# Full attention on one core: 64-row tiles for every score, and ScalarE's units in three banks of their own

## The chip, the cores and the metric

The program runs on one core of a Trainium2 chip. The metric is the device time of one execution, in microseconds (us); lower is better. The kernel before ran three times: 2509.73 us in the median, from 2497.12 to 2515.42.

PE is TensorE's matmuls and PEld its weight loads, DVE is VectorE, ACT is ScalarE, POOL is GpSimd, SP is SyncE.

## What is computed

Two layers, each an attention and a mixture of experts. The change touches only the attention of the second layer (all tokens of a batch see each other). Cut to that:

```python
# x: 4 batches x 1024 tokens x 128; 16 heads of 8
def proj(W, b):
    return (x @ W + b).reshape(B, T, NUM_HEADS, HEAD_DIM).transpose(0, 2, 1, 3)
q = _rope(proj(Wq, bq))
k = _rope(proj(Wk, bk))
v = proj(Wv, bv)
scores = jnp.einsum('bhqd,bhkd->bhqk', q, k) / jnp.sqrt(HEAD_DIM)
attn = jax.nn.softmax(scores, axis=-1)
ctx = jnp.einsum('bhqk,bhkd->bhqd', attn, v)
return ctx.transpose(0, 2, 1, 3).reshape(B, T, D_MODEL) @ Wo + bo
```

## The kernel before

The stages follow one another: first layer's normalization and routing, its banded attention, its experts, the same again for the second layer with `full_attention` (L893) as attention, and a last combination. Each stage is one program for each engine, and semaphores tie the engines together.

`full_attention` works through 4 batches with 4 groups of 4 heads each, so through 16 phases (`phase`, k). A head has 32 rows of the partitions ("strips"): three copies of its 8 dimensions, split into a high and a low part, and two rows, HI and LO, through which the negative maximum of a query's scores goes into the matmul. The scores are computed twice. The first time they have queries in the partitions and serve only for the maximum (`first_scores`, L1130, a "maximum unit": two heads, 512 keys each, into two banks; `seek_max`, L1249, reduces them on DVE). The second time they have keys in the partitions (`second_scores`, L1178), the maximum already subtracted; ACT takes the exponential into `probT` (L1343), and `weigh` (L1191) multiplies it with the values into the sums of bank 7 ("context" in the prediction: four heads in four 32-column tiles).

A phase has 16 steps. The order in a step is written out by hand in PE's `phase` (L1203): a maximum unit of the next phase, three second scores, the second maximum unit, the context of the step before, the extra units (`units[2:]`), the fourth second score. The extra units are the turned sums (`turn_sums`, L1148, in steps 2 and 10, divided by `divide`, L1274), the turned maximum in step 14 (`turn_max`, L1141 and L1267, which adds it to `qm`), the strips of the phase after next in steps 11 and 12 (`spread_strips`, L1122, there ahead of the first maximum unit), and once in each batch the rotated projections (`rotate`, L1109 and L1231, in steps 1 to 4 of one phase), the values (L1115), the turned context (L1154) and the output projection (L1161).

The eight PSUM banks are shared out so: banks 0 to 3 are a ring of two slots of two banks, through which all units but the second scores go, in one order for all engines (`Ring`, L981). PE may fill a slot once the unit two before it is emptied, by DVE or (strips) by ACT. Banks 4 to 6 take the second scores in turn: a score may start when the exponential three before it is done (L1186). Bank 7 has the sums.

In the first scores a head is a tile of 32 rows, and the two matmuls of a unit use two different strips of rows. In the second scores a head is a tile of 128 rows: POOL's `pad` (L1071) makes four copies of the keys from `ks`, each with zeros outside one head's strip, so that all four heads' `qm` can be multiplied with each. ACT's `keep_strips` (L1308) copies a strip unit of 1024 columns at once, the keys with a one added in rows HI and LO.

The first phase is preceded by a part (`begin`) that rotates, projects, spreads two phases' strips and seeks all 32 maximum units of the first phase. The last phase seeks no maxima. A loop of three rounds (`program`, L1016) holds four phases in each round.

Of the kernel before, what the change touches and what calls it, by code (L numbers as in the profile page):

```python
# [10 lines left out]
B, S, D = 4, 1024, 128  # L11
# [881 lines left out]
def full_attention(nc, x, xnT, w, biases, cos, sin, spread, strip, wo, ident, scatter, sb, ps, sem, alone):  # L893
# [15 lines left out]
    qs, ks, qm = (sb("a1_" + n, [P, 2, S], F32R) for n in ("qs", "ks", "qm"))  # L909
    padded = sb("a1_padded", [P, 2, GH, S], F32R)  # L910
# [7 lines left out]
    xnb_ready, ring_full, dve_free, act_free = sem("a1_xnb_ready"), sem("a1_ring_full"), sem("a1_dve_free"), sem("a1_act_free")  # L918
    rope_step, rolled_ready, high_ready, split_ready = (sem("a1_rope_step"), sem("a1_rolled_ready"), sem("a1_high_ready"),
                                                       sem("a1_split_ready"))  # L920
    v_zeroed, spread_ready = sem("a1_v_zeroed"), sem("a1_spread_ready")
    max_joined, padded_ready, scored, exped = sem("a1_max_joined"), sem("a1_padded_ready"), sem("a1_scored"), sem("a1_exped")
# [4 lines left out]
    SPREAD_AT = 11  # L927

    def strip_rows(i):

        return slice(i * SH, (i + 1) * SH)
# [10 lines left out]
    def first_units():  # L942
        return ([("rotate", 0, kind, c) for kind in range(2) for c in range(NQC)] + [("values", 0)]
                + [("spread", k, kind) for k in range(2) for kind in range(2)] + [("max", 0, n) for n in range(NMAX)]
                + turning(0, False))

    def phase_units(k, last=False):
# [10 lines left out]
        if k == G:  # L958
            at[0].append(("values", 1))
            at[3].append(("turn_ctx",))  # L960
            at[4].append(("out", 0))
            at[5].append(("out", 1))
        if not (last and k + 2 >= G):
            for kind in range(2):
                at[SPREAD_AT + kind].insert(0, ("spread", k + 2, kind))
# [4 lines left out]

    def flat(units):
        return sum(units, [])

    LAST_UNITS = [("sums", G - 1, 1), ("turn_ctx",), ("out", 0), ("out", 1)]
    BEFORE_LOOP = first_units() + flat(phase_units(0))
    IN_LOOP = flat(sum((phase_units(k) for k in range(1, G + 1)), []))
    N_LOOP, A_LOOP = len(IN_LOOP), sum(u[0] == "spread" for u in IN_LOOP)
    D_LOOP = N_LOOP - A_LOOP
    assert N_LOOP % 2 == 0 and [u[0] for u in BEFORE_LOOP[-2:]] == [u[0] for u in IN_LOOP[-2:]]

    class Ring:  # L981


        def __init__(self, b, n=0, counts=(0, 0), freed=(), at=None):
            self.b, self.n, self.counts, self.freed, self.at = b, n, list(counts), list(freed), dict(at or {})

        def again(self, b):
            return Ring(b, self.n, self.counts, self.freed, self.at)

        def take(self, unit):  # L990

            by_act = unit[0] == "spread"
            self.counts[by_act] += 1
            self.at[unit] = (by_act, self.counts[by_act])
            self.freed.append(self.at[unit])
            self.n += 1
            return self.n - 1

        def full(self, n):
            return ONE + self.b * N_LOOP + n + 1  # L1000

        def free(self, engine, mark):

            by_act, count = mark
            if by_act:
                engine.wait_ge(act_free, ONE + self.b * A_LOOP + count)
            else:
                engine.wait_ge(dve_free, ONE + self.b * D_LOOP + count)

        def wait_done(self, engine, unit):  # L1010
            self.free(engine, self.at[unit])
# [3 lines left out]

    def program(engine, begin, phase, end):  # L1016

        ring = Ring(0)
        begin(ring)
        phase(ring, 0, 0)  # L1020
        with engine.Fori(0, B - 1) as b:
            inner = ring.again(b)
            for k in range(1, G + 1):
                phase(inner, b, k)
        ring = ring.again(B - 1)
        for k in range(1, G):
            phase(ring, B - 1, k, True)
# [501 lines left out]
```

## Time and profile before

| | us |
|---|---|
| three runs, median (lowest to highest) | 2509.73 (2497.12 to 2515.42) |
| the profiled execution, its own time | 2496.01 |
| its span, first to last instruction | 2494.3 |
| mean granted TensorE clock, of full speed | 0.933 |
| PE busy | 2130.8 (85%) |
| PEld busy | 1254.6 (50%) |
| DVE busy | 1548.9 (62%) |
| ACT busy | 1281.7 (51%) |
| POOL busy | 758.0 (30%) |

The busy times are sums over the whole span and so an average over stages with different limits. The second attention runs from about 1300 to 2296 us of the span. In it the order of single instructions tells more than the sums: PE works through one list without reordering it, so the distance of two starts is what the earlier one costs PE. Durations of matmuls overlap and their ends are modelled; starts are what to read.

### The profile page before, as it was taken

The numbers are of one execution on the slowest core, as the hardware profiler recorded it, in microseconds if no ns is written. First come the engines' busy times: TensorE is split into PE (matmuls) and PEld (weight loads), VectorE is DVE, ScalarE is ACT, GpSimd is POOL, SyncE is SP. The second block draws the span as 40 slices with busy tenths as digits, with TensorE's granted clock in tenths as the row PEclk, the third lists the DMA queues.
The fourth block names the chain that finished last, engine by engine and source line by source line (L and its number), as shares of the span: only waits on it lengthen the run. The fifth ranks groups of instructions, "written<-read, shape, count | busy, mean of one in ns | idle before, by whom it ended". The sixth has DMA issues, their size and how long they took to land. (4 is left out here: it accounts for less than half of the span.)

```text
span 2494.3 us, 44727 instructions
## 1 busy us (share of the span) xinstructions
PE 2130.8 (85%) x12912; PEld 1254.6 (50%) x12913; DVE 1548.9 (62%) x3346; ACT 1281.7 (51%) x3047; POOL 758.0 (30%) x688
## 2 busy tenths in 40 slices
PE   4699989989999979997126999999999999996991
PEld 3366666666676656664123444434443444332671
DVE  5587768767777742222547777767777777761331
ACT  1255555545555545564000666656666666665440
POOL 0343433334343401111736033223231313110115
PEclk9999999999999989998556999989999999998995
DMA  8000000000000011111200000000000000001112
GB/s 260 26 16 16 28 20 16 16 17 27 21 16 16 18 51 39 39 39 44 72 13 9 1 1 1 7 5 1 1 9 2 1 1 9 1 1 66 43 46 73
DMA packets 53802, 67.99 MB, mean 27 GB/s; under 512 B 9313, under 2 KB 42977, under 8 KB 52962
## 3 DMA queue, kind: packets, MB, share of 16 engines
q1 hardware_dynamic: 43618, 45.03, 5.6%
q0 software_dynamic: 9984, 20.47, 2.7%
q8 instruction: 104, 1.70, 0.3%
q14 instruction: 96, 0.79, 0.1%
HBM read 41.35 MB, written 24.12 MB: 26 GB/s over the span
## 5 line engine op out<-in xcount | busy, mean ns | idle before, releaser
L1343 ACT ACTIVATE a_probT<-ps 128x512 f32<-128x512 f32 x1024 | 558.0, 599 | 344.5 <-PE ps L1188 344.2
L1251 DVE TENSOR_REDUCE a_halfmax<-ps 128x2 f32<-128x1024 f32 x512 | 616.2, 1222 | 175.9 <-PE ps L1137 158.9
L1188 PE MATMUL ps<-a_qm,a_padded 128*128 128x512 f32 x1024 | 378.8, 451 | 5.1 <-ACT a_probT L1343 5.1
L1078 POOL TENSOR_SCALAR a_padded<-a_ks,strip 128x1024 fp32r<-128x1024 f32 x64 | 180.9, 2842 | 594.0 <-PE ps L1188 588.9
L1188 PEld LDWEIGHTS ps<-a_qm,a_padded 128*128 128x128 f32 x1024 | 176.1, 189 | 235.1 <-ACT a_probT L1343 155.1
L1137 PE MATMUL ps<-a_ks,a_qs 32*128 32x512 f32 x1024 | 268.1, 519 | 26.2 <-DVE a_halfmax L1251 11.7
L357 PE MATMUL ps<-a_xnb,a_w_qk 128*128 128x512 f32 x512 | 254.0, 621 | 35.2 <-DMA a_w_qk<-in_qkv 19.5
L1199 PE MATMUL ps<-a_probT,a_vaug 128*32 128x512 f32 x2048 | 276.4, 612 | 0.7 <-ACT a_probT L1343 0.7
L316 POOL TENSOR_TENSOR a_qk<-a_rope 128x512 f32<-128x512 f32 x128 | 163.2, 1287 | 357.7 <-DVE a_rope L450 356.7
L535 ACT ACTIVATE a_prob<-a_masked,a_negmax 128x256 f32<-128x256 f32 (+1 forms) x512 | 247.0, 486 | 14.6 <-DVE a_negmax L467 14.6
L805 POOL DMA_DIRECT2D rows_out<-e_y x120 | 64.7, 540 | 474.6 <-DVE e_y L890 435.9
L1137 PEld LDWEIGHTS ps<-a_ks,a_qs 32*128 32x128 f32 x1024 | 98.8, 190 | 217.2 <-issue 100.1
L544 ACT COPY a_probT<-ps 128x512 f32<-128x512 f32 x112 | 65.6, 586 | 251.7 <-PE ps L390 251.7
L467 DVE CUSTOM_DVE_ANT_0 a_masked<-ps,mask 128x256 f32<-128x256 f32 (+1 forms) x512 | 177.0, 400 | 10.5 <-PE ps L380 10.5
L885 DVE TENSOR_TENSOR e_h<-e_act_out,ps 128x512 f32<-128x512 f32 x76 | 52.3, 688 | 191.2 <-ACT e_act_out L858 191.2
L357 PEld LDWEIGHTS ps<-a_xnb,a_w_qk 128*128 128x128 f32 x512 | 89.6, 195 | 111.6 <-issue 68.2
L390 PE MATMUL ps<-ident,a_prob 128*128 128x128 f32 x960 | 127.3, 274 | 15.0 <-ACT a_prob L535 15.0
L410 PE MATMUL ps<-a_probT,a_v 128*64 128x128 f32 x1920 | 137.5, 285 | 0.0
L479 DVE COPY a_probT<-ps 128x512 f32<-128x512 f32 (+1 forms) x128 | 83.7, 654 | 79.6 <-PE ps L390 79.5
L838 PE MATMUL ps<-down,e_hT 128*128 x960 | 127.2, 276 | 0.0
L390 PEld LDWEIGHTS ps<-ident,a_prob 128*128 128x128 f32 x960 | 109.1, 142 | 18.8 <-ACT a_prob L535 18.1
L492 DVE TENSOR_TENSOR a_ctxT<-ps,a_scale 128x256 f32<-128x256 f32 x128 | 54.4, 425 | 101.4 <-ACT a_scale L552 98.0
(187 smaller groups left out, 3395.5 us busy)
## 6 DMA issues: line engine op xcount, KB each, us to landing
a_w_qk<-in_qkv SPq DMA_DIRECT2D x16, 512.0 KB, 3.5
e_xt<-rows_in SPq DMA_DIRECT2D x120, 64.0 KB, 1.7
rows_out<-e_y POOLq DMA_DIRECT2D x120, 64.0 KB, 1.8
rows_in<-n_zeros SPq DMA_DIRECT2D x1, 4864.0 KB, 29.3
up<-in_up SPq DMA_DIRECT2D x2, 2048.0 KB, 14.6
down<-in_down SPq DMA_DIRECT2D x2, 2048.0 KB, 7.6
rows_in<-n_zeros SPq DMA_DIRECT2D x1, 2816.0 KB, 38.5
x<-in_x SPq DMA_DIRECT2D x8, 256.0 KB, 4.4
```

The lines of the kernel that those rows point to most:

```text
L316: nc.gpsimd.tensor_tensor(qk[:, u % NQK, :], rope[:, u % 2, 0, :], rope[:, u % 2, 1, :], ALU.add).then_inc(qk_ready, 1)
L357: ins = nc.tensor.matmul(banks[:, half, :], w_qk[:, at:at + P], xnb[:, tokens(c)], start=True, stop=True)
L390: ins = nc.tensor.transpose(ps[:, 4 + h // 2, (h % 2) * 256 + half * W:(h % 2) * 256 + (half + 1) * W], prob[:, m % 2, h, half * W:(half + ...
L410: ins = nc.tensor.matmul(ps[odd * HD:(odd + 1) * HD, 6, pair * W:(pair + 1) * W], v[:, n - 1 + half, h * HD:(h + 1) * HD], probT[:, m % 2, ...
L467: nc.vector.tensor_tensor_reduce(masked[:, m % 2, h, keys(m)], score_view(m, last)[:, h % 2, h // 2, keys(m)], mask[:, keys(m)], -(HD ** - ...
L535: nc.scalar.activation(prob[:, m % 2, h, keys(m)], masked[:, m % 2, h, keys(m)], ACT.Exp, bias=negmax[:, m % 2, h:h + 1], scale=-1.0, accu ...
L1078: nc.gpsimd.tensor_scalar(padded[:, k % 2, i, :], ks[:, k % 2, :].bitcast(F32), strip[:, 2 + i:3 + i], None, ALU.mult).then_inc(padded_rea ...
L1137: ins = nc.tensor.matmul(banks[:, j, :], qs[rows, k % 2, t * P:(t + 1) * P], ks[rows, k % 2, c * CH:(c + 1) * CH], start=True, stop=True)
L1188: nc.tensor.matmul(ps[:, 4 + (k * NSCORE + u) % 3, :], padded[:, k % 2, i, kt * P:(kt + 1) * P], qm[:, k % 2, qc * CH:(qc + 1) * CH], star ...
L1199: ins = nc.tensor.matmul(SUMS[i * SH:(i + 1) * SH, :], vaug[:, kt, (k % G) * GH + i, :], probT[:, (step * GH + i) % NPB, :], start=kt == 0 ...
L1251: nc.vector.tensor_reduce(halfmax[:, k % 2, t, 2 * pair:2 * pair + 2, c], banks, AX.X, ALU.max, negate=True).then_inc(dve_free, 1)
L1343: nc.scalar.activation(probT[:, u % NPB, :], ps[:, 4 + (k * NSCORE + u) % 3, :], ACT.Exp, scale=HD1 ** -0.5).then_inc(exped, 1)
```

## The change

It is inside `full_attention` and the tables it gets.

- Every score, first and second, gets a tile of 64 rows: two heads' strips. For each phase ACT writes `padded` in two versions (even and odd heads), each with zeros in the strips of the other parity, and it is used by the first and second scores alike. `padded` has four buffers, one for each group; `ks` and POOL's `pad` are gone.
- The four heads of a step come in the order 0, 2, 1, 3, so that consecutive second scores lie in different halves of the rows. A maximum unit pairs heads 0 and 2, or 1 and 3, again one in each half.
- The order of a step: maximum unit, two second scores, second maximum unit, third score, context of the step before, fourth score, extra units, line units.
- Banks 4 to 6 become a "line" with its own order: the second scores and all that ACT takes over or had: strips, values, turned context, each in units of one bank (512 columns). Banks 0 to 3 keep the maximum units, rotations, turned maxima, turned sums and the output. Values and turned context move from DVE to ACT.
- The line's units: strips of the phase after next at the ends of steps 9 to 12, values in steps 0 and 1 and turned context in steps 3 and 4 of a batch's first phase in the loop, the output in steps 5 and 6 (before in 4 and 5).
- One semaphore wait fewer in DVE's `rotate`; the wait on `split_ready` for a strip unit is on its own half.

```diff
-    SPREAD_AT = 11
+    SPREAD_AT = 9
+    HEADS = (0, 2, 1, 3)
+    def half_rows(i):
+        return slice(i // 2 * 2 * SH, (i // 2 + 1) * 2 * SH)
...
+    def phase_line(k, last=False):
+        at = [[] for _ in range(NSTEP)]
+        if k == G:
+            for c in range(2):
+                at[c].append(("values", 1, c))
+                at[3 + c].append(("turn_ctx", c))
+        if not (last and k + 2 >= G):
+            for kind in range(2):
+                for c in range(NQC):
+                    at[SPREAD_AT + kind * NQC + c].append(("spread", k + 2, kind, c))
+        return at
...
+    def line_bank(n):
+        return ps[:, 4 + n % 3, :]
...
-            def pad(ring, b, k):
-                ring.wait_done(pool, ("spread", k, 1))
-                if k >= 2:
-                    pool.wait_ge(scored, ONE + (b * G + k - 1) * NSCORE)
-                alone(pool)
-                for i in range(GH):
-                    nc.gpsimd.tensor_scalar(padded[:, k % 2, i, :], ks[:, k % 2, :].bitcast(F32), strip[:, 2 + i:3 + i], None,
-                                            ALU.mult).then_inc(padded_ready, 1)
...
                 for j in range(2):
-                    rows = strip_rows(2 * pair + j)
-                    ins = nc.tensor.matmul(banks[:, j, :], qs[rows, k % 2, t * P:(t + 1) * P], ks[rows, k % 2, c * CH:(c + 1) * CH],
-                                           start=True, stop=True)
+                    rows = half_rows(2 * j + pair)
+                    ins = nc.tensor.matmul(banks[:, j, :], qs[rows, k % 2, t * P:(t + 1) * P],
+                                           padded[rows, k % G, pair, c * CH:(c + 1) * CH], start=True, stop=True)
...
+            def fill_line(ring, line, b, units):
+                for n, unit in take_all(line, units):
+                    if unit == ("turn_ctx", 0):
+                        ring.wait_done(pe, ("sums", G - 1, 1))
+                    if n >= 3:
+                        line.wait_free(pe, n - 3)
+                    line_kinds[unit[0]](line, b, line_bank(n), *unit[1:]).then_inc(line_full, 1)
+            def second_scores(ring, line, b, k, step, i):
+                n = line.take(("exp", k, step, i))
+                if step == i == 0:
+                    ring.wait_done(pe, ("turn", k))
+                line.wait_free(pe, n - 3)
                 qc, kt = step // TB, step % TB
-                nc.tensor.matmul(ps[:, 4 + (k * NSCORE + u) % 3, :], padded[:, k % 2, i, kt * P:(kt + 1) * P],
-                                 qm[:, k % 2, qc * CH:(qc + 1) * CH], start=True, stop=True).then_inc(scored, 1)
+                rows = half_rows(HEADS[i])
+                nc.tensor.matmul(line_bank(n), padded[rows, k % G, HEADS[i] % 2, kt * P:(kt + 1) * P],
+                                 qm[rows, k % 2, qc * CH:(qc + 1) * CH], start=True, stop=True).then_inc(line_full, 1)
...
-                    fill(ring, b, units[0:1])
-                    for i in range(3):
-                        second_scores(ring, b, k, step, i)
-                    fill(ring, b, units[1:2])
+                    fill(ring, line, b, units[0:1])
+                    for i in range(2):
+                        second_scores(ring, line, b, k, step, i)
+                    fill(ring, line, b, units[1:2])
+                    second_scores(ring, line, b, k, step, 2)
                     if step:
-                        weigh(ring, b, k, step - 1)
+                        weigh(line, b, k, step - 1)
                     elif k:
-                        weigh(ring, b, k - 1, NSTEP - 1)
-                    fill(ring, b, units[2:])
-                    second_scores(ring, b, k, step, 3)
+                        weigh(line, b, k - 1, NSTEP - 1)
+                    second_scores(ring, line, b, k, step, 3)
+                    fill(ring, line, b, units[2:])
+                    fill_line(ring, line, b, more)
...
+            def keep_strips(ring, b, bank, k, kind, c):
+                at = slice(c * CH, (c + 1) * CH)
+                if kind:
+                    for odd in range(2):
+                        ins = nc.scalar.activation(padded[:, k % G, odd, at], bank, ACT.Identity, bias=strip[:, 1 + odd:2 + odd],
+                                                   scale=strip[:, 3 + odd:4 + odd])
+                else:
+                    ins = nc.scalar.activation(qs[:, k % 2, at], bank, ACT.Identity, bias=strip[:, 0:1])
+                return ins
+            def keep_values(ring, b, bank, ahead, c):
+                return nc.scalar.copy(vaug[:, 4 * c:4 * c + 4, :, 0:HD1], bank.rearrange("p (t h d) -> p t h d", h=NH, d=HD1))
+            def keep_ctx(ring, b, bank, c):
+                return nc.scalar.activation(ctxT[:, c * CH:(c + 1) * CH], bank, ACT.Identity, bias=biases[:, 4:5])
...
                         if k or u >= NPB:
                             act.wait_ge(weighted, ONE + (b * G + k) * NSTEP + (u - NPB) // GH + 1)
-                        act.wait_ge(scored, ONE + (b * G + k) * NSCORE + u + 1)
-                        nc.scalar.activation(probT[:, u % NPB, :], ps[:, 4 + (k * NSCORE + u) % 3, :], ACT.Exp,
-                                             scale=HD1 ** -0.5).then_inc(exped, 1)
+                        n = line.take(("exp", k, step, i))
+                        line.wait_full(act, n)
+                        nc.scalar.activation(probT[:, u % NPB, :], line_bank(n), ACT.Exp, scale=HD1 ** -0.5).then_inc(line_free, 1)
+                    keep(ring, line, b, more)
```

## Rows read from the trace of the kernel before

**Rows 1.** Busy us by stretch: PE, PEld, DVE, ACT, POOL (instructions), granted clock, DMA share, GB/s
```profile
1400.00:1500.00 100.00, 97.89 (x501) 40.61 (x499) 75.18 (x87) 66.18 (x119) 27.98 (x13) 1.00 0.00 1
```

**Rows 2.** PE's timeline, one regular step: start, us, engine, line, operation, out<-in, count
```profile
1481.71 1.06 PE L1199 MATMUL ps<-a_probT,a_vaug 128*32 128x512 f32 x8
1482.70 0.49 PE L1188 MATMUL ps<-a_qm,a_padded 128*128 128x512 f32 x1
1483.13 0.50 PE L1137 MATMUL ps<-a_ks,a_qs 32*128 32x512 f32 x2
1483.56 0.96 PE L1188 MATMUL ps<-a_qm,a_padded 128*128 128x512 f32 x3
1484.45 0.49 PE L1137 MATMUL ps<-a_ks,a_qs 32*128 32x512 f32 x2
```

**Rows 3.** PE's timeline, contexts that begin and end a plain phase of 16 steps
```profile
1433.43 1.06 PE L1199 MATMUL ps<-a_probT,a_vaug 128*32 128x512 f32 x8
...
1488.06 1.06 PE L1199 MATMUL ps<-a_probT,a_vaug 128*32 128x512 f32 x8
```

**Rows 4.** PE's timeline, last phase, from one fourth score to the next
```profile
2237.74 0.96 PE L1188 MATMUL ps<-a_qm,a_padded 128*128 128x512 f32 x3
2238.98 0.50 PE L1188 MATMUL ps<-a_qm,a_padded 128*128 128x512 f32 x1 [0.28 <-ACT a_probT L1343]
2239.41 1.07 PE L1199 MATMUL ps<-a_probT,a_vaug 128*32 128x512 f32 x8
2240.41 0.96 PE L1188 MATMUL ps<-a_qm,a_padded 128*128 128x512 f32 x3
```

**Rows 5.** ACT's timeline, last phase, the four exponentials from that fourth score on
```profile
2238.33 2.06 ACT L1343 ACTIVATE a_probT<-ps 128x512 f32<-128x512 f32 x4 [0.31 <-PE ps L1188]
```

**Rows 6.** PE's timeline, first attention, pairs of 64-row tiles and what follows
```profile
611.80 0.29 PE L380 MATMUL ps<-a_k_hi,a_q_lo 64*128 64x256 f32 x2
611.92 0.28 PE L380 MATMUL ps<-a_k_lo,a_q_hi 64*128 64x256 f32 x2
612.13 1.12 PE L357 MATMUL ps<-a_xnb,a_w_qk 128*128 128x512 f32 x2
```

**Rows 7.** PE's timeline: a rotation, turned sums, an output projection
```profile
1500.18 1.98 PE L1112 MATMUL ps<-a_xnb,qkv 128*128 128x512 f32 x4
...
1526.01 0.66 PE L1151 MATMUL ps<-ident,a_summed_sb 128*128 128x128 f32 x4
...
1618.87 1.16 PE L1164 MATMUL ps<-wo,spread 128*128 128x128 f32 x8
```

**Rows 8.** DVE's timeline: ends of rotation and sums, maximum placed and added, output added
```profile
1502.87 0.74 DVE L1236 SCALAR_TENSOR_TENSOR a_rope<-ps,bias,sin 128x512 f32<-128x512 f32 x1
...
1526.99 0.48 DVE L1279 TENSOR_TENSOR a_ctx<-ps,a_rinv 128x32 f32<-128x32 f32 x4
...
1539.00 0.22 DVE L1265 TENSOR_TENSOR a_placed<-a_negmax,a_placed 128x32 f32<-128x32 f32 x1
...
1540.93 1.22 DVE L1271 TENSOR_TENSOR a_qm<-a_qs,ps 128x1024 fp32r<-128x1024 f32 x1 [0.58 <-PE ps L1145]
...
1620.55 0.69 DVE L1289 TENSOR_TENSOR x<-ps,x 128x512 f32 x1 [1.01 <-PE ps L1164]
```

**Rows 9.** DVE's timeline, ahead of the first phase: 32 reduces back to back
```profile
1328.48 36.29 DVE L1251 TENSOR_REDUCE a_halfmax<-ps 128x2 f32<-128x1024 f32 x32 [10.07 <-PE ps L1137]
```

**Rows 10.** PE's timeline at the low clock: context, score, maxima
```profile
1663.94 1.94 PE L1199 MATMUL ps<-a_probT,a_vaug 128*32 128x512 f32 x8
1665.80 0.80 PE L1188 MATMUL ps<-a_qm,a_padded 128*128 128x512 f32 x1
1666.53 0.79 PE L1137 MATMUL ps<-a_ks,a_qs 32*128 32x512 f32 x2
```

**Rows 11.** Busy us by stretch, columns as in rows 1: after a loop's end, and in the last phase
```profile
1665.00:1670.00 5.00, 5.00 (x19) 1.89 (x16) 1.83 (x3) 2.76 (x5) 5.00 (x3) 0.50 0.00 0
2240.00:2260.00 20.00, 18.23 (x99) 6.70 (x91) 0.74 (x5) 15.68 (x31) 0.00 (x0) 1.00 0.00 0
```

More of the change, by code:

```diff
@@ L958, in phase_units @@
         if k == G:
[L959 to L965, printed above, removed]
+            at[5].append(("out", 0))
+            at[6].append(("out", 1))
         if k == 2 and not last:
@@ L969, in phase_units, with line_order @@
         return at
+    def phase_line(k, last=False):
[9 more added lines that the diff above has]
+        return at
+    def line_order(k, last=False):
+        return [[("exp", k, step, i) for i in range(GH)] + more for step, more in enumerate(phase_line(k, last))]
@@ L1098, in phase, with rotate @@
                         for c in range(NQC):
-                            split(ring, b, 1, kind, c)
+                            split(ring, line, b, 1, kind, c)
                 if k == G:
                     scatter.step(pool, b + 1)
-                for unit in flat(phase_units(k, last)):
-                    ring.take(unit)
-            program(pool, begin, phase, lambda ring: None)
+            program(pool, begin, phase, lambda ring, line: None)
         @block.tensor
         def _(pe):
-            def rotate(ring, b, banks, ahead, kind, c):
+            def rotate(ring, line, b, banks, ahead, kind, c):
                 pe.wait_ge(xnb_ready, ONE + b + ahead + 1)
@@ L1294, in empty @@
-            def empty(ring, b, units):
-                for unit in units:
-                    n = ring.take(unit)
-                    if unit[0] != "spread":
-                        dve.wait_ge(ring_full, ring.full(n))
-                        kinds[unit[0]](ring, b, banks_at(n), *unit[1:])
-            def phase(ring, b, k, last=False):
-                empty(ring, b, flat(phase_units(k, last)))
-            program(dve, lambda ring: empty(ring, 0, first_units()), phase, lambda ring: empty(ring, B - 1, LAST_UNITS))
+            kinds = {"rotate": rotate, "max": seek_max, "turn": turn_max, "sums": divide, "out": add_out}
@@ new lines, in empty, with begin, phase @@
+            def empty(ring, line, b, units):
+                for n, unit in take_all(ring, units):
+                    ring.wait_full(dve, n)
+                    kinds[unit[0]](ring, line, b, banks_at(n), *unit[1:])
+            def begin(ring, line):
+                take_all(line, first_line())
+                empty(ring, line, 0, first_units())
+            def phase(ring, line, b, k, last=False):
+                units, order = phase_units(k, last), line_order(k, last)
+                for step in range(NSTEP):
+                    empty(ring, line, b, units[step])
+                    take_all(line, order[step])
```

262 lines of the change are left out of this document (120 added, 142 removed).

## Prediction

> **What bounds the kernel now.** I read the busy times by stretch first, then the order of single instructions on PE, DVE and ACT. In the second attention stage [rows 1] PE is busy 97.89 of 100 us at the full granted clock (2.4 GHz), DVE 75.18, ACT 66.18, POOL 27.98. A busy PE alone proves nothing, since the ends of matmuls are modelled, so the order of a regular step decides [rows 2]: context (eight matmuls, 0.99 us to the next start), fourth score (0.43), a maximum unit (0.43), three scores (0.89), the second maximum unit (0.43, as the first). That is 3.17 us, each start falls where the one before ends, and no wait is printed. PE sets the step.
>
> Where the 3.17 goes is in the same rows. One score alone takes 0.43, three together 0.89, so a further score of the same shape costs 0.23. About 0.20 is paid each time the tile shape changes, and it changes five times in a step: 128-row scores, 32-row maxima, context in 32-column tiles, score, maxima, and back to the scores. Two maximum matmuls cost no more than one score, 0.43: they run side by side.
>
> A plain phase (16 steps) lasts 54.63 us [rows 3]. 16 x 3.17 is 50.7; the other 3.9 is strips, the turned maximum and two turned sums.
>
> There is a second limit under the first. In the last phase no maxima are sought [rows 4], and the step is 2.67: from the fourth score to the third of the next step 1.24, from there to the context 0.43, from there to the next fourth score 1.00. The third score waits for the bank of the fourth (three banks), and ACT begins that exponential 0.59 after the score's start [rows 5] and ends it 0.6 later. ACT's four take 2.06, so ACT has room; the ring of score, exponential, bank, score and context sets this step.
>
> **Regular step after.** All scores have 64-row tiles, and between two contexts PE issues fourth score, two maxima, two scores, two maxima, third score: eight matmuls which alternate between the halves of the array. Do halves overlap? The first attention has such pairs with 256 moving columns [rows 6]: a pair starts every 0.12, and the last pair is left after 0.21. So with 512 columns I take 0.23 for each pair, as for one score, and 0.11 to enter. PE is ready for the third score 0.11 + 3 x 0.23 = 0.8 after the fourth; without overlap at 0.11 + 7 x 0.23 = 1.72. I take 0.8, as the rows with the same tile shape and operand type show the overlap. The bank of the fourth score comes at 1.24 and nothing in the change touches that ring: same three banks, same order around the context, and one score between two changes of shape still costs 0.43. So the step falls from 3.17 to 1.24 + 0.43 + 1.00 = 2.67, not to the 2.1 that PE would need (0.43 + 3 x 0.23 + 0.99). DVE needs two reduces; 32 in a row took 36.29 [rows 9], 1.13 each, so 2.26 of 2.67: it follows.
>
> **Steps with extras.** Now an extra unit stands behind the fourth score, 0.43 after its start, and the second maximum unit stands ahead of the third score. That maximum unit needs the ring slot of an extra of the same ring, and everything behind it (third score, context) waits for DVE. A delay is therefore what passes 1.24.
> - Turned sums: from PE's start to the end of DVE's products 1.46 [rows 7, 8]. 0.43 + 1.46 + 0.05 for the release + 0.23 for the maxima = 2.17, so +0.93.
> - Strips, now four line units, each takes one of the three banks. Two matmuls make the unit ready 0.43 + 0.59 + 0.23 = 1.25 after the fourth score. ACT keeps queries with one instruction (0.6, like an exponential of that width [rows 5]) and padded keys with two (1.1), and the third score needs that bank: 1.9 or 2.4, so +0.68 and +1.17, two of each. One shares its step with turned sums, together +1.0. Strips and that sum: +4.0.
> - Turned maximum: DVE has four reduces in two steps, three small operations of 0.2 and the sum into qm, 1.22 behind a wait of 0.58 [rows 8]: 4.52 + 0.6 + 1.80 = 6.9 against 5.34, so +1.6.
> - ACT's copies of the sums ahead of an exponential: 0.1 each, +0.2.
>
> Plain phase: 16 x 2.67 + 0.93 + 4.0 + 1.6 + 0.2 = 49.4, against 54.63: -5.2. Fifteen phases: -78.
>
> **Extras once in a batch**, three times in the loop. Rotation: from PE's start to DVE's end 3.43 [rows 7, 8]. After, 0.43 + 3.43 + 0.05 + 0.23 = 4.14, +2.9; before, behind the context and ahead of the score, 0.99 + 3.43 + 0.1 + 0.43 = 4.95 against 3.17, +1.8. So +1.1 in each of four steps, and +0.4 where it meets the sums: +4.8. Output projection: 2.37 to DVE's end, 3.08 after, +1.84; before its matmuls last 1.16, about 0.9 of it on PE's path, so +0.9 twice, +1.9. Values and context move from DVE to ACT in halves. Four turned blocks take 0.66 (the row of the sums), the values like the eight matmuls of the output 1.16; with 0.6 on ACT the third score comes at 1.85 and 2.25, +0.6 and +1.0, twice each, 3.2 against about 2.65 before (whole units on PE's path, 1.8 and 0.85): +0.6. A batch loses 7.3, three lose 22.
>
> **Costed at nothing.** POOL's padding goes (its 27.98 us of 100 [rows 1] hold it); it ran a phase ahead, and PE waited for no padding in the step above, so this frees POOL and not the path. The weight load for 64 rows has the same 128 columns and is hidden under the pair before it, as in [rows 6]; if the cover failed it would cost as in the rival without overlap. The last phase has no maxima and keeps its 2.67. Ahead of the first phase the 32 reduces run back to back [rows 9] and stay; strips kept in halves let them begin about 1 us earlier, and at the end the context is turned and kept in halves, about 1 us again.
>
> **The sum**: -78 + 22 - 2 = -58. The profiled execution took 2496.0, so its like would take 2438. The median of the runs before is 2509.7 and 13.7 above that execution; I put half of that on top: **2445 us**. Bounds of the prices: if every extra cost only what it cost before (3.9 per phase, nothing lost per batch), 2496 - 15 x 8.0 - 2 = 2374; if each cost half as much again (6.7 x 0.5 x 15 + 22 x 0.5 = 61), 2499.
>
> **Rivals.**
> 1. *Extras hide.* A delayed step could give DVE and ACT time that shortens the next; then an extra costs about half of my price, 6.7 x 0.5 x 15 = 50 less; with half of this, 2420. Against it: the next step is set by its own ring of 2.67, which can't catch up. Chance 0.10.
> 2. *The halves don't overlap across units of different kinds.* The pairs of [rows 6] are of one unit without waits between them; here each score and each unit brings its own. Then the third score goes at 1.72, a regular step takes 3.15, and with nine regular steps in a plain phase, 0.48 each, and 1.8 in the strip and sum steps, the loop gets back 15 x 6.1, less 13 for the batch steps, 79: 2445 + 79 = 2524, within 1% of before. Against it stand [rows 6] and the 0.43 for a pair of maxima. Chance 0.14.
> 3. *The clock falls (the other side).* PE would now wait in every step for a bank. After a pause at the loop's end there are stretches at the low level (1.2 GHz), clock 0.50 [rows 11], where a context takes 1.86 and a score 0.73 [rows 10]. A step after would cost there about 1.24 + 0.25 + 0.73 + 1.86 = 4.1, 1.4 more than 2.67. From 58/1.4 = 41 slow steps of the 240 on, nothing is left; 120 slow ones give 2445 + 168 = 2613, slower. Against it: the last phase waits for a bank in every step too (0.28 in [rows 4]) and had clock 1.00 in 2240 to 2260 [rows 11]. The Trainium skill ("TensorE: Matmul & The Clock Gate", section "A second HAM failure mode: psum-queue depth-cycling") tells of a kernel that cycles through PSUM banks, whose PE idles briefly between groups, and whose clock swings between both levels. By that rule the time would be that of this rival; the trace of the last phase disagrees, with 1.00 beside its waits of 0.28. Chance 0.09.
> 4. *The change buys nothing for another reason*, a wait of 0.25 or more in every step that I don't see, 240 x 0.25 = 60: 2505. Chance 0.05.
>
> **How the numbers follow.** My forecast has 0.62, with a range of its own from 2415 to 2480. About 1% is what a measurement of this kernel can tell from no change (2485 to 2535). Faster: 0.62 + 0.10 = 0.72. Same: rival 2, most of rival 4, less its tail above 2535: 0.17. Slower: rival 3 and that tail: 0.11. The range for 8 in 10 takes in rival 1 and the upper bound of the prices: 2400 to 2495.
>
> **What would show it.** Regular steps of 2.6 to 2.7 from context to context, with PE waiting ahead of the third score for ACT, prove the ring; 3.1 without a wait proves rival 2; about 2.3 proves me wrong on the ring. Steps with rotation should be longer than before, 5.6 against 4.95, with PE waiting for DVE ahead of the second maximum unit. Strip steps should be 3.3 to 3.9 with PE waiting for ACT's strips. DVE's busy share in the stage should rise from 75 to above 80 per 100 us, POOL's nearly vanish. Granted clock below 1.00 in the loop, beyond the spells after a loop's end, would be rival 3. The prediction is wrong above all if a third score need not wait for the fourth's bank, or if the halves run one after the other.

## The result, and the profile after

| | before | after |
|---|---|---|
| median (lowest to highest), us | 2503.6 (2497.12 to 2515.42) | 2429.39 (2425.55 to 2432.61) |
| ratio, 95% interval | 1 | 0.9698 (0.9651 to 0.9745) |
| the profiled execution, its own time | 2496.01 | 2432.61 |
| its mean granted clock | 0.933 | 0.921 |

Each kernel ran four times for this comparison. The changed kernel is 3.0% faster.

The top of the page of the kernel after has its sums:

```profile
span 2430.9 us, 44702 instructions
PE 2026.0 (83%) x12912; PEld 1200.7 (49%) x12913; DVE 1524.4 (63%) x3338; ACT 1312.6 (54%) x3127; POOL 578.8 (24%) x624
```

PE is 105 us less busy than before and the span 63 us shorter, so PE's idle time has grown. POOL lost its padding. Where PE now waits stands in the page's costliest groups (busy us, mean ns, then idle us before them and what ended most of it):

```profile
L1252 DVE TENSOR_REDUCE a_halfmax<-ps 128x2 f32<-128x1024 f32 x512 | 601.4, 1219 | 133.9 <-PE ps L1139 132.1
L1192 PEld LDWEIGHTS ps<-a_qm,a_padded 64*128 64x128 f32 x1024 | 160.1, 186 | 328.8 <-ACT a_probT L1362 276.0
```

The weight loads of the second scores stood 328.8 us idle, 276.0 of it until an exponential had ended. Only the smaller part of that is a wait for a bank of the line. PEld's timeline of one regular step, ahead of its fourth and of its third score:

```profile
1428.36 0.18 PEld L1192 LDWEIGHTS ps<-a_qm,a_padded 64*128 64x128 f32 x1 [0.84 <-ACT a_probT L1362]
...
1429.55 0.18 PEld L1192 LDWEIGHTS ps<-a_qm,a_padded 64*128 64x128 f32 x1 [0.43 <-ACT a_probT L1362]
```

The 0.84 ahead of the fourth score passes while PE is still at the context's matmuls, whose weights are loaded by then; over 240 steps that is some 200 of the 276 us. The 0.43 ahead of the third score is the wait for the fourth score's bank. DVE's reduces waited 132.1 us for PE; whether DVE sets the step is tried below.

The busy times by stretch, with the columns of [rows 1], for the same 100 us as there and for a longer piece of the loop:

```profile
1400.00:1500.00 100.00, 91.51 (x512) 36.17 (x504) 77.19 (x92) 69.49 (x128) 11.12 (x11) 1.00 0.00 1
1430.00:1640.00 210.00, 196.13 (x1138) 79.87 (x1137) 164.47 (x190) 153.19 (x281) 22.58 (x23) 1.00 0.01 4
```

PE has fallen from 97.89 to 91.51 of 100, at the full clock. The order of a regular step shows why. PE's timeline of the kernel after, with a step of turned sums behind the regular one (columns as in [rows 2]):

```profile
1428.37 0.50 PE L1192 MATMUL ps<-a_qm,a_padded 64*128 64x512 f32 x1
1428.37 0.72 PE L1139 MATMUL ps<-a_padded,a_qs 64*128 64x512 f32 x2
1428.71 0.62 PE L1192 MATMUL ps<-a_qm,a_padded 64*128 64x512 f32 x2
1428.94 0.61 PE L1139 MATMUL ps<-a_padded,a_qs 64*128 64x512 f32 x2
1429.55 0.49 PE L1192 MATMUL ps<-a_qm,a_padded 64*128 64x512 f32 x1
1429.97 1.06 PE L1202 MATMUL ps<-a_probT,a_vaug 128*32 128x512 f32 x8
1430.97 0.49 PE L1192 MATMUL ps<-a_qm,a_padded 64*128 64x512 f32 x1
1431.39 0.66 PE L1153 MATMUL ps<-ident,a_summed_sb 128*128 128x128 f32 x4
...
1432.91 0.51 PE L1139 MATMUL ps<-a_padded,a_qs 64*128 64x512 f32 x2 [0.20 <-DVE a_ctx L1280]
...
1433.58 1.06 PE L1202 MATMUL ps<-a_probT,a_vaug 128*32 128x512 f32 x8
```

The fourth score and the first maxima start together at 1428.37, two scores follow 0.34 later and the second maxima 0.23 after those: scores and maxima in opposite halves overlap. The third score starts at 1429.55, 1.18 after the fourth, the context 0.42 later, the next fourth score 1.00 after that: a step of 2.60 between fourth scores, 3.17 before [rows 2]. The next step, with the sums, has 3.60 or 3.61 from context to context, and there PE waits for DVE's products ahead of the second maxima.

Outside the hardware loop the same step takes 2.67. PE's and ACT's timelines of the first phase (it lies ahead of the loop):

```profile
1384.51 0.50 PE L1192 MATMUL ps<-a_qm,a_padded 64*128 64x512 f32 x1
...
1385.76 0.50 PE L1192 MATMUL ps<-a_qm,a_padded 64*128 64x512 f32 x1
```
```profile
1385.11 2.07 ACT L1362 ACTIVATE a_probT<-ps 128x512 f32<-128x512 f32 x4 [0.60 <-PE ps L1192]
...
1428.90 2.06 ACT L1362 ACTIVATE a_probT<-ps 128x512 f32<-128x512 f32 x4 [0.55 <-PE ps L1192]
```

The second row of ACT belongs to the loop's step above. The exponential starts 0.60 after the fourth score outside the loop (1384.51 to 1385.11) and 0.53 in it (1428.37 to 1428.90), and the third score moves with it, 1.25 against 1.18.

A plain phase in the loop, from the context that begins it to the one that begins the next (PE's timeline, as [rows 3]):

```profile
1427.37 1.07 PE L1202 MATMUL ps<-a_probT,a_vaug 128*32 128x512 f32 x8
...
1476.98 1.06 PE L1202 MATMUL ps<-a_probT,a_vaug 128*32 128x512 f32 x8
```

49.61 against 54.63. **Where the 63 us of the two profiled executions came from.** The first context stands at 1377.91 before and 1377.76 after, the 241st at 2244.84 and 2181.70. The stretch between fell from 866.93 to 803.94, by 62.99, the rest of the program by 0.4. In it fifteen phases gain 5.0 each, 75. The units that come once in a batch take 18.2 beyond a plain phase (rotations 11.6, values 2.1, turned context 1.3, outputs 3.1) where they took 12.8, so three batches lose 16. The spells at the low clock after a loop's end cost 7.8 instead of 11.4, a gain of 3.6. 75 - 16 + 3.6 = 62.6.

### The profile page after: what moved, and what is told of

The parts are those of the page before. It is cut to its first block and busy times, and to the rows that moved or that the text cites. A ratio compares the mean times of both kernels' runs of the same rounds, so it can differ in the third digit from the quotient of the medians.

```text
span 2430.9 us, 44702 instructions
## 1 busy us (share of the span) xinstructions
PE 2026.0 (83%) x12912; PEld 1200.7 (49%) x12913; DVE 1524.4 (63%) x3338; ACT 1312.6 (54%) x3127; POOL 578.8 (24%) x624
## 5 line engine op out<-in xcount | busy, mean ns | idle before, releaser
L1252 DVE TENSOR_REDUCE a_halfmax<-ps 128x2 f32<-128x1024 f32 x512 | 601.4, 1219 | 133.9 <-PE ps L1139 132.1
L1362 ACT ACTIVATE a_probT<-ps 128x512 f32<-128x512 f32 x1024 | 544.4, 602 | 248.2 <-PE ps L1192 247.3
L1192 PE MATMUL ps<-a_qm,a_padded 64*128 64x512 f32 x1024 | 362.5, 445 | 28.6 <-ACT a_padded L1315 18.0
L1192 PEld LDWEIGHTS ps<-a_qm,a_padded 64*128 64x128 f32 x1024 | 160.1, 186 | 328.8 <-ACT a_probT L1362 276.0
L1139 PE MATMUL ps<-a_padded,a_qs 64*128 64x512 f32 x1024 | 284.3, 475 | 44.4 <-DVE a_halfmax L1252 24.5
L1139 PEld LDWEIGHTS ps<-a_padded,a_qs 64*128 64x128 f32 x1024 | 117.3, 192 | 126.6 <-DVE a_halfmax L1252 47.6
L838 PEld LDWEIGHTS ps<-down,e_hT 128*128 128x128 f32 x960 | 117.5, 193 | 0.0
```

Of the source, the lines that this page charges most:

```text
L838: ins = nc.tensor.matmul(ps[:, 6 + j, 0:D], hT[:, 1 - j, f * P:(f + 1) * P], row(w_down, down_of * FB + f), start=f == 0, stop=f == FB - 1 ...
L1139: ins = nc.tensor.matmul(banks[:, j, :], qs[rows, k % 2, t * P:(t + 1) * P], padded[rows, k % G, pair, c * CH:(c + 1) * CH], start=True, s ...
L1192: nc.tensor.matmul(line_bank(n), padded[rows, k % G, HEADS[i] % 2, kt * P:(kt + 1) * P], qm[rows, k % 2, qc * CH:(qc + 1) * CH], start=Tru ...
L1252: nc.vector.tensor_reduce(halfmax[:, k % 2, t, pair::2, c], banks, AX.X, ALU.max, negate=True).then_inc(dve_free, 1)
L1362: nc.scalar.activation(probT[:, u % NPB, :], line_bank(n), ACT.Exp, scale=HD1 ** -0.5).then_inc(line_free, 1)
```

## Experiments

The theory: the gain comes from fewer changes of tile shape on PE (five in a step before, two after), and stops at the ring of fourth score, exponential, bank, third score and context. Rivals: DVE's reduces or PE's own list set the new step; one other part of the change carries the gain. Times are medians; the changed kernel's is 2429.4. half_exp, half_reduce, rows128 and max32 ran once each. The runs come from three chips, on which the kernel before took 2499 to 2510 us, so small differences are read from the steps in the traces. The units moved to ACT and POOL's freedom were not undone alone.

**The ring: half_exp and half_reduce.** Halve the exponential, or halve the reduce, and see which moves the step. In half_exp the other half of `probT` is set to one beforehand.

```diff
-  nc.scalar.activation(probT[:, u % NPB, :], line_bank(n), ACT.Exp, scale=HD1 ** -0.5).then_inc(line_free, 1)
+  nc.scalar.activation(probT[:, u % NPB, 0:CH // 2], line_bank(n)[:, 0:CH // 2], ACT.Exp, scale=HD1 ** -0.5).then_inc(line_free, 1)
```
```diff
   # half_reduce, the input of seek_max's tensor_reduce
-  banks
+  banks[:, :, 0:CH // 2]
```

> The exponential takes only the first 256 of 512 columns (the other half of the probabilities is a constant, so the output is not the attention's); everything else is the changed kernel. My theory: the regular step is the ring from the fourth score over its exponential and its bank to the third score, the context and back, 1.18 + 0.42 + 1.00 = 2.60 in the loop. An exponential of 256 columns takes about 0.37 to 0.40 instead of 0.60 (the copies of 256 columns elsewhere in the trace take 0.36), so the ring and with it the step fall by 0.2 to about 2.40, where DVE's two reduces (2.36) come next; strip steps also lose 0.2. The whole: 2432 - 15 x (9 x 0.2 + 0.8) = about 2393 us. Rival, PE or DVE sets the step: ACT waits in every step already, so nothing changes, 2.60 and 2430.

> The maximum reduces take only the first 256 of 512 columns of each bank (the maximum is that of half the keys); everything else is the changed kernel. A reduce falls from 1.22 to about 0.7 us. My theory: DVE does not set the regular step, so it stays at 2.60 although DVE's work falls by 1.1 per step; only the two steps of the turned maximum (3.34 + 3.70) lose about 1.0 together, and the 32 reduces ahead of the first phase about 17: 2432 - 15 - 17 = about 2400. Rival, DVE sets the step (its two reduces are 2.36 of 2.60): the regular step falls to 2.1 to 2.3, the whole to below 2350.

The half exponential gave 2404.5 us (I had expected 2393), regular steps of 2.39 to 2.46. Four exponentials take 1.35 instead of 2.06 (ACT's timeline, half_exp), and two contexts in a row stand 2.39 apart (PE's):

```profile
1424.16 1.35 ACT L1363 ACTIVATE a_probT<-ps 128x256 f32<-128x256 f32 x4 [1.04 <-PE ps L1193]
```
```profile
1427.50 1.06 PE L1203 MATMUL ps<-a_probT,a_vaug 128*32 128x512 f32 x8
...
1429.89 1.06 PE L1203 MATMUL ps<-a_probT,a_vaug 128*32 128x512 f32 x8
```

The next limit lies close behind the ring: DVE's reduces now run without a break, six in 7.28 us, so 2.43 for the two of a step (DVE's timeline, half_exp).

```profile
1424.34 7.28 DVE L1253 TENSOR_REDUCE a_halfmax<-ps 128x2 f32<-128x1024 f32 x6 [0.22 <-PE ps L1140]
```

The half reduce gave 2405.1 too, but by other means: its regular step stays at 2.61 (PE's timeline, half_reduce), though DVE idles 1.4 us between pairs of reduces (DVE's).

```profile
1411.67 1.06 PE L1202 MATMUL ps<-a_probT,a_vaug 128*32 128x512 f32 x8
...
1414.28 1.06 PE L1202 MATMUL ps<-a_probT,a_vaug 128*32 128x512 f32 x8
```
```profile
1413.43 1.29 DVE L1252 TENSOR_REDUCE a_halfmax<-ps 128x2 f32<-128x512 f32 x2 [1.41 <-PE ps L1139]
```

It wins 15.6 us ahead of the first phase, where the reduces run alone (first context at 1362.15), and 0.53 in each turned maximum, 8 us in fifteen phases. So, as the changed kernel stands, ACT's exponential is in the ring and DVE's reduce is not. In half_exp the strip steps kept their 3.36, 3.75 and 4.12, which I had not expected: there the ring runs through ACT's keeping of the strips, not through an exponential.

**The parts: heads_in_order, third_first, rows128 and max32.** Each undoes one part alone: the order of the heads; the third score's place; the 64-row tile of the second scores; that of the first scores.

```diff
   # heads_in_order
-  HEADS = (0, 2, 1, 3)
+  HEADS = (0, 1, 2, 3)
```
```diff
   # third_first
-  for i in range(2):
+  for i in range(3):
       second_scores(ring, line, b, k, step, i)
   fill(ring, line, b, units[1:2])
-  second_scores(ring, line, b, k, step, 2)
```
```diff
   # rows128, in second_scores
-  rows = half_rows(HEADS[i])
+  rows = slice(0, P)
```
```diff
   # max32 and max32_again, in first_scores
-  rows = half_rows(2 * j + pair)
+  rows = slice((2 * j + pair) * SH, (2 * j + pair + 1) * SH)
```

> One part undone alone: the heads of a step go 0, 1, 2, 3, so that the first two second scores lie in the same half of the array, and the last two in the other; all else as in the changed kernel. My theory: PE is then ready for the third score about 0.23 later, 1.0 after the fourth score, still ahead of the bank at 1.18; regular steps stay at 2.60. Strip steps for the queries, in which PE's own work sets the third score, get up to 0.23 longer: 2429 + 15 x 2 x 0.2 = about 2435, the same within the measurement. Rival, the alternation is what the overlap lives on and the regular step follows it: 2.83, about 2460.

> One part undone alone: the third score stands ahead of the second maximum unit again (as before the change), all else as in the changed kernel. My theory: the third score waits for the fourth's bank, and what stands between it and the context is on the ring: 1.18 to the third score, then 0.23 for the maxima behind it and 0.42 to the context, 1.00 to the fourth score, 2.83 instead of 2.60. Steps behind an extra, where the second maximum unit's wait for DVE sets the time, lose nothing or gain 0.2. A plain phase gets 9 x 0.23 - 0.4 = 1.7 longer, the whole about 2429 + 25 = 2455. Rival, the place of the third score does not matter since PE has slack in the step (2.1 of work in 2.60): 2430.

> One part undone alone: the second scores multiply all 128 rows again (with the keys in two versions this adds up the scores of two heads, so the output is not the attention's; the work of each instruction is as before the change). Maxima stay at 64 rows. My theory: five changes of shape in a step as before: fourth score 0.43, maxima 0.43, two scores 0.66, maxima 0.43, third score 0.43, context 0.99, together 3.37, with no wait ahead of the third score. Plain phase about 58, the whole at the full clock about 2429 + 15 x 8.5 = 2555. Rival, only the tile of the maxima matters (max32): 2.60 to 2.8.

> One part undone alone: the first scores (maximum units) have 32-row tiles again, on one strip each, as before the change; second scores stay at 64 rows, and order, line and POOL's freedom stay. My theory: what the change bought is the changes of tile shape; they come back, five in a step: 0.43 each for fourth score, maxima, two scores together, maxima, third score, and 0.99 for the context, so PE sets 3.14 and the wait ahead of the third score vanishes. Plain phase 49.6 + 9 x 0.54 + some in the steps with extras (0.2 to 0.5 each) = about 56, the whole 2432 + 15 x 6 = about 2520. Rival: the new order of the step or the units moved to ACT brought the time, and the tile of the maxima does not matter: step 2.60, 2430.

> The kernel of max32 once more, unchanged. It took 2725 us where the sum of its steps at the full clock gives about 2520, since the granted clock stood at the low level through long stretches. If that belongs to this mix of 32-row and 64-row tiles, the mean clock is again below 0.90 and the time above 2550; if it was that one execution, about 2520 at a clock above 0.92. The regular step at the full clock is 3.14 either way.

*heads_in_order*: 2427.3 us, 0.9705 of before (0.9675 to 0.9736), every step as in the changed kernel. Consecutive second scores need not lie in different halves; within the ring's 1.18 us PE has time for them either way.

*third_first*: 2467.1 us (expected 2455), 0.9863 (0.9832 to 0.9894), regular steps of 2.83 to 2.84. PE's timeline, from the fourth score on:

```profile
1442.72 0.49 PE L1192 MATMUL ps<-a_qm,a_padded 64*128 64x512 f32 x1
...
1443.90 0.49 PE L1192 MATMUL ps<-a_qm,a_padded 64*128 64x512 f32 x1 [0.22 <-ACT a_probT L1361]
1443.99 0.64 PE L1139 MATMUL ps<-a_padded,a_qs 64*128 64x512 f32 x2
1444.56 1.06 PE L1202 MATMUL ps<-a_probT,a_vaug 128*32 128x512 f32 x8
```

The third score still comes 1.18 after the fourth, but now the maxima stand between it and the context: 0.66 instead of 0.42. The strip steps get the same 0.23 longer, which I had not expected. The place of the third score is worth about 38 us.

*rows128*: 2540.9 us (expected 2555), above its kernel before (2499.25). With the other parts in place, the tile of the second scores is worth about 111 us, more than the whole change gains. PE's timeline of one step:

```profile
1443.65 1.07 PE L1202 MATMUL ps<-a_probT,a_vaug 128*32 128x512 f32 x8
1444.65 0.49 PE L1192 MATMUL ps<-a_qm,a_padded 128*128 128x512 f32 x1
1445.07 0.50 PE L1139 MATMUL ps<-a_padded,a_qs 64*128 64x512 f32 x2
1445.51 0.73 PE L1192 MATMUL ps<-a_qm,a_padded 128*128 128x512 f32 x2
1446.17 0.49 PE L1139 MATMUL ps<-a_padded,a_qs 64*128 64x512 f32 x2
```

Each change from 128 to 64 rows is paid again: one score 0.42, two maxima 0.44, two scores 0.66, with no wait. The regular step is 3.37, 0.20 above that of before: with the third score alone behind the second maxima the shape changes six times in a step, once more than before.

*max32*: 2725.4 us where I expected 2520. At the full clock its steps are as expected, 3.13 each, PE's timeline:

```profile
1487.40 1.07 PE L1202 MATMUL ps<-a_probT,a_vaug 128*32 128x512 f32 x8
1488.40 0.49 PE L1192 MATMUL ps<-a_qm,a_padded 64*128 64x512 f32 x1
1488.82 0.50 PE L1139 MATMUL ps<-a_padded,a_qs 32*128 32x512 f32 x2
1489.25 0.50 PE L1192 MATMUL ps<-a_qm,a_padded 64*128 64x512 f32 x2
...
1490.54 1.06 PE L1202 MATMUL ps<-a_probT,a_vaug 128*32 128x512 f32 x8
```

0.43 for every group between two changes of shape, and a plain phase of 56.0 instead of 49.6: 6.4 x 15 = 96 us for the tile of the first scores. By this sum the other 200 us are the clock. Busy times by stretch, max32, columns as in [rows 1]:

```profile
1380.00:1390.00 10.00, 10.00 (x32) 2.97 (x30) 3.94 (x5) 4.13 (x8) 0.00 (x0) 0.50 0.00 0
1390.00:1430.00 40.00, 40.00 (x118) 12.56 (x116) 17.30 (x17) 17.24 (x30) 0.00 (x0) 0.50 0.00 0
```

and the kernel after in the first of these stretches:

```profile
1380.00:1390.00 10.00, 9.84 (x62) 3.63 (x62) 9.12 (x8) 8.05 (x16) 0.00 (x0) 1.00 0.01 2
```

Both kernels come into the first phase at 0.50, from the maxima that wait for DVE. The kernel after is at 1.00 from 1380 on; max32, without a break in PE's work, stays at 0.50 until about 1479, with steps of 5.48. A second run of it on another chip, *max32_again*, gave 2788.8 (ratio 1.115, 1.1074 to 1.1226). The first stretch is there again, the later ones lie elsewhere; the row takes in most of one, and the start of the next behind the loop's end:

```profile
2200.00:2400.00 200.00, 197.97 (x655) 69.56 (x653) 94.45 (x106) 93.12 (x162) 0.00 (x0) 0.58 0.00 1
```

So the low clock belongs to this kernel and not to one execution. Nor is it the chips: half_exp on the first of them had a mean clock of 0.936 and early_split on the second 0.923.

**Where the extras go: b_late, extras_early, early_late and early_split.** In the changed kernel a ring unit (sums, rotation, output) holds up the second maxima, and with them the third score and the context. Four ways around it: put the second maxima of the following step behind the context (b_late, where `late` marks a step after a ring extra); put the extras ahead of the fourth score (extras_early); both, late only after rotations and outputs (early_late); extras ahead of the fourth score except where a line unit shares the step (early_split).

```diff
   # b_late
+  late = step and len(phase_units(k, last)[step - 1]) > 2
+  if not late:
       fill(ring, line, b, units[1:2])
   second_scores(ring, line, b, k, step, 2)
   weigh(...)
+  if late:
+      fill(ring, line, b, units[1:2])
   second_scores(ring, line, b, k, step, 3)
```
```diff
   # extras_early
+  fill(ring, line, b, units[2:])
   second_scores(ring, line, b, k, step, 3)
-  fill(ring, line, b, units[2:])
```
```diff
   # early_split
+  early = [] if more else units[2:]
+  fill(ring, line, b, early)
   second_scores(ring, line, b, k, step, 3)
-  fill(ring, line, b, units[2:])
+  fill(ring, line, b, units[2 + len(early):])
```

> Only in a step that follows one with an extra unit of the ring (turned sums, rotations, outputs, the turned maximum), the second maximum unit moves behind the context, so that a third score and a context no longer stand behind its wait for DVE; all other steps as in the changed kernel. My theory: the delay of those steps is that wait. Turned sums 3.60 falls to about 3.2 (PE's own work then sets it), the second step of the turned maximum 3.70 to about 2.9, rotations 5.66 to about 4.5, outputs 4.15 to about 3.6: 15 x 1.6 + 3 x 5.8 = 41 less, about 2388, ratio to the kernel before about 0.953. Rival, the delay is PE's own work and the changes of tile shape around the extra, which this order only adds to: 2430 or a little above.

> Only the order changes: extra units of the ring go ahead of the fourth score instead of behind it. My theory: what a step with an extra costs is the chain from the context over the extra on PE, its work on DVE, the released slot, the second maximum unit and the third score to the next context; ahead of the fourth score the extra starts 0.43 earlier, but the regular ring gets PE's part of the extra in its path. Turned sums: 0.99 + 1.46 + 0.05 + 0.66 = 3.16 instead of 3.60. Rotations: 0.99 + 3.43 + 0.05 + 0.66 = 5.13 instead of 5.66. Outputs 4.07 instead of 4.15. Second step of the turned maximum 3.5 instead of 3.70. The whole: 15 x 1.1 + 3 x 2.4 = 23 less, 2406, ratio to the kernel before about 0.961. Rival, such steps are set by PE's work and the changes of shape: unchanged, 2429, or longer, since the fourth score and with it the next third one come later.

> As extras_early, and in a step that follows a rotation or an output the second maximum unit stands behind the context, as in b_late, but not behind turned sums and the turned maximum, where it had to be paid back in the step after. My theory: as extras_early, and rotations fall further, to about 4.5, with 0.9 paid back once after the last of them; outputs to about 3.7. The whole about 6 less than extras_early: 2400, ratio about 0.958. Rival: the payback takes all of it, as extras_early.

> As extras_early, but in steps that also have a line unit (strips, values, context) the ring's extra stays behind the fourth score. My theory: there the strip unit sets the time and the turned sums ahead of the fourth score only delay it, 3.95 against 3.75: 15 x 0.2 = 3 less than extras_early, about 2414, not told from it. Rival: no difference.

*b_late*: 2421.5 us (0.9645, 0.9611 to 0.968), not 2388. The sums step falls from 3.60 to 2.89, but the next one rises from 2.60 to 3.48. PE's timeline:

```profile
1432.97 1.07 PE L1202 MATMUL ps<-a_probT,a_vaug 128*32 128x512 f32 x8
...
1435.79 0.49 PE L1139 MATMUL ps<-a_padded,a_qs 64*128 64x512 f32 x2 [0.63 <-DVE a_halfmax L1256]
...
1436.45 1.06 PE L1202 MATMUL ps<-a_probT,a_vaug 128*32 128x512 f32 x8
```

The late unit is reduced late, and the second maxima of the next step wait for its slot: 0.63 for DVE at 1435.79. The debt is paid one step later: a plain phase takes 49.8, 0.2 more than in the changed kernel. What b_late gains lies in the batch units, where the rotations take 9.0 beyond a plain phase instead of 11.6.

*extras_early*: 2417.4 (0.9658, 0.9627 to 0.9689), not 2406. Its sums step is 3.19, rotations 5.23, outputs 3.72, but the step where sums and strips meet rises from 3.75 to 3.95. Sums and strips both have 128-row tiles and were neighbours; now the fourth score's 64 rows stand between them. From the first start behind the context to the first maxima PE takes 1.68 (1454.49 to 1456.17) instead of 1.47 (1453.65 to 1455.12). A plain phase gains 0.46, where I had put 1.1.

*early_late*: 2422.4 (0.9683, 0.9651 to 0.9715), not 2400: rotations of 4.52, 6.35, 4.95 and 4.95, then a step of 3.48. The step behind the outputs takes 3.48 as well. Put together, the two edits bring nothing over extras_early, by the same debt.

*early_split*: 2411.6 (0.9643, 0.9593 to 0.9693), sums 3.19, sums with strips 3.75, plain phase 48.95 to 49.0. It is the best version run, faster than both kernels in the median. The intervals of its ratio and of the changed kernel's overlap, but the trace shows where it gains: about 0.66 in each of 15 phases, 1.1 more with a batch's rotations and 0.8 more with its outputs are 16 of the 18 us between the medians. Against extras_early a plain phase is 0.2 shorter, as expected; the times of the two are not told apart.

## Why the prediction held, and where it missed

The mechanism I called likeliest is the one that runs, and 2429.4 lies in its range. The terms, one by one:

| term | predicted | measured |
|---|---|---|
| regular step, loop (outside) | 2.67 | 2.60 (2.66 to 2.67) |
| sums step | 3.60 | 3.60 |
| two query strip steps, one with sums | 3.35, 3.67 | 3.36, 3.75 |
| key strip step | 3.84 | 4.12 |
| turned maximum, two steps | 6.94 | 3.34 + 3.70 = 7.04 |
| rotation step | 5.57 | 5.66 |
| output step | 4.51 | 4.15 |
| plain phase | 49.4 | 49.6 |
| fifteen phases, batch units | -78, +22 | -75, +16 |
| ahead of the first phase, tail | -1, -1 | -0.15, -0.3 |
| profiled execution | 2438 | 2432.6 |
| median | 2445 | 2429.4 |

- **What bounds a step.** Confirmed: PE's five changes of shape before, the ring after. The Trainium skill ("TensorEngine Tiling (Array Packing)", section "Key Properties") says that changing the tiling mode drains TensorE. The steps of rows128 and max32, longer by 0.5 to 0.8 where shapes alternate again, agree that such a change costs time; the drain itself is in no row.
- **The regular step was 0.07 too long.** I read 1.24 from the last phase [rows 4], which runs outside the loop. In the loop the exponential starts 0.07 sooner after its score. What makes that difference was not tried and stays open.
- **The key strips were mis-sized.** I priced ACT's two instructions at 1.1, two exponentials back to back. They take 1.45 (ACT's timeline of the kernel after), and the third score comes 2.69 after the fourth (PE's), not 2.4:

```profile
1451.48 0.69 ACT L1318 ACTIVATE a_qs<-ps,strip 128x512 fp32r<-128x512 f32 x1
...
1458.59 1.45 ACT L1315 ACTIVATE a_padded<-ps,strip 128x512 fp32r<-128x512 f32 x2
```
```profile
1457.40 0.49 PE L1192 MATMUL ps<-a_qm,a_padded 64*128 64x512 f32 x1
...
1460.09 0.50 PE L1192 MATMUL ps<-a_qm,a_padded 64*128 64x512 f32 x1 [0.65 <-ACT a_padded L1315]
```

  In a plain phase the two misses cancel: nine regular steps at 0.07 less, two strip steps at 0.28 more.
- **The output was mis-sized the other way.** I took 2.37 from PE's start to DVE's end, from the first of a batch's two outputs [rows 7, 8], where DVE starts 1.68 after PE. In the second, in the kernel before, DVE starts 1.33 after PE's 1622.93, and in the kernel after in both, here 1.32 after PE's 1608.23, so 2.01 to its end. DVE's timelines, before and after:

```profile
1624.26 0.69 DVE L1289 TENSOR_TENSOR x<-ps,x 128x512 f32 x1 [0.76 <-PE ps L1164]
```
```profile
1609.55 0.69 DVE L1287 TENSOR_TENSOR x<-ps,x 128x512 f32 x1 [1.19 <-PE ps L1164]
```

  Why the first output of before starts late stays open.

- **The rotations.** The single step went as predicted, PE waiting for DVE ahead of the second maxima: 0.94 in the row below. The units of a batch cost 16 us more than before, not 22. I put 4.8 a batch on rotations and 3.6 came, since the rotation that meets the sums takes 6.05, as before (6.07), where I had added 1.5. The outputs lost 1.3 a batch, not 1.9.

```profile
1481.99 0.50 PE L1139 MATMUL ps<-a_padded,a_qs 64*128 64x512 f32 x2 [0.94 <-DVE a_rope L1245]
```

- **From the profiled execution to the median** the step failed: I added half of 13.7 to 2438, because the median of before lay that far above its profiled execution. The kernel after has its four runs within 7 us, and the profiled one is the highest of them. This step and the sum's own 5.4 make the 16 us between 2445 and 2429. That 5.4 is small partly by luck: the phases gained 3 less than forecast, the batch units lost 6 less.
- **A spell I did not price**: the low clock after the loop's ends, 3.6 us shorter in all.
- **Signs.** PE's wait for ACT ahead of the third score came as named (0.43, in its weight load), the long rotation steps and the key strips' wait too, but those steps 0.2 us beyond the upper end I gave. With query strips the weight load waits 0.32 for ACT (1452.22), but PE is at the second maxima meanwhile: its own list and the bank are ready together. DVE has 77 to 78 of 100 us, not above 80; POOL 11.
- **Rivals.** That extras hide is refuted: the batch units got longer, and behind a sums step of 3.60 the next is 2.60 again, not less. That halves do not overlap is refuted by the first timeline above: fourth score and maxima start together. The clock: PE waits for a bank in the regular steps of 1430 to 1640, and the granted clock there is 1.00. The Trainium skill ("TensorE: Matmul & The Clock Gate", section "A second HAM failure mode: psum-queue depth-cycling") tells of a kernel that cycles through PSUM banks and whose clock swings between both levels; this stretch does not show that swing. The price of a low clock was real all the same: max32 paid about 200 us, while PE was busy 40.00 of 40.

## What to carry to other kernels

Count the changes of tile shape between the starts of one step before counting matmuls: here each costs about 0.2 us, and giving neighbours one shape, in opposite halves of the rows, let them overlap. Then look for the ring that comes next, read its length in the part of the program where it will run, and price every extra against it: what delays a ring of two slots is paid one step later if it is only moved. A kept bank costs its engine's own instruction, so take the price from one of the same function and output.

## What was not expected of the hardware

- A low clock without a wait: with 32-row maxima between 64-row scores PE was busy 40.00 of 40 us at 0.50, for some 100 us, and did so on two chips (mean clock 0.849 and 0.814, against 0.921 with 64-row maxima). Why this mix keeps the clock low is open.
- ACT's Identity with a bias for each partition, 512 columns from PSUM, takes 0.69. With a scale for each partition as well (the keys) it takes 0.78, two in a row 1.45. An exponential of that size takes 0.60, four in a row 2.06. Both kinds overlap by about 0.1; the keys' price is in the single instruction.
- An exponential starts 0.53 after its matmul's start inside the hardware loop and 0.60 outside it, in one kernel and with the same instructions.
